# A gated graph network with residual norm: the last slot's candidate in token halves, and a changed ending

## What was changed

In the last slot the candidate is computed for tokens 0 to 255 into `ps_c`, then for tokens 256 to 511 into `ps_r`, each for both outputs; TensorE waits for the last part of `rh` ahead of both. Tanh, difference, product and sum go by the four parts. For both streams x, which still lies in `h0` in feature layout, is added to the state before the last step, so the last sum gives state plus x; the sums with `x_res` and its last loads go. Statistics of the last group are taken from PSUM. ScalarE normalises stream 0's group and half of stream 1's (as y = state * rstd + shift, with the shift from GpSimd), VectorE the other half. The last store is cut in two.

```diff
@@ sync: last iteration
-                if k in (3, 4):
+                if k in (3, 4) and not last:
                     load_x_res(i, k - 3, first)
...
+            sp.wait_ge(end_normed, 1)
+            sp.dma_start(out[GROUPS - 2]..., y[0][:, :, :]).then_inc(stored[0], 16)
+            for j, half in enumerate((slice(0, GB // 2), slice(GB // 2, GB))):
+                if j == 0:
+                    sp.wait_ge(end_normed, 2)
+                else:
+                    sp.wait_ge(norm_done, by_group(ITERS - 1, 0))
+                sp.dma_start(out[GROUPS - 1]...[:, half, :], y[1][:, half, :]).then_inc(stored[1], 16)
@@ tensor
+                if last and k == SLOTS - 1:
+                    pe.wait_ge(tanh_done, by_slot(*before(i, k), 1))
+                    pe.wait_ge(rh_lo_done, by_slot(i, k, 1))
+                    pe.wait_ge(r_sig, by_slot(i, k, 1))
+                    for ps, tokens in zip(END_PS, HALVES):
+                        for o in range(C):
+                            gate(ps, o, "w5", a, True, False, tokens)
+                        for o in range(C):
+                            gate(ps, o, "u5", rh, False, True, tokens).then_inc(c_done, 1)
+                    return
...
-                pe.wait_ge(end_h_done, j + 1)
+                pe.wait_ge(end_h_done, C * (j + 1))
@@ scalar: behind the last slot
+            for j, o in END_PARTS:
+                act.wait_ge(c_done, end_by(j, o))
+                nc.scalar.activation(cand[:, o, HALVES[j]], END_PS[j][:, o, HALVES[j]], ACT.Tanh,
+                                     bias=gate_bias[:, 2, o:o + 1]).then_inc(tanh_done, 1)
+            act.wait_ge(end_shift, 1)
+            act.wait_ge(stored[0], (ITERS - 1) * 16)
+            for b in range(GB):
+                ins = nc.scalar.activation(y[0][:, b, :].rearrange("p (c d) -> p c d", c=C), ytok[0][:, :, b, :],
+                                           ACT.Identity, bias=shift[:, 0, b:b + 1], scale=rstd[0][:, b:b + 1])
+            ins.then_inc(end_normed, 1)
+            act.wait_ge(end_shift, 2)
+            act.wait_ge(stored[1], (ITERS - 1) * 16)
+            for b in range(GB // 2):
+                ins = nc.scalar.activation(y[1][:, b, :], ps_a[:, 0, b * D:(b + 1) * D], ACT.Identity,
+                                           bias=shift[:, 1, b:b + 1], scale=rstd[1][:, b:b + 1])
+            ins.then_inc(end_normed, 1)
@@ vector
+                old = h_of(qk)
+                if t == T - 1 and isinstance(qi, int) and qi == ITERS - 1:
+                    dve.wait_ge(with_x, C)
+                    old = h0[s]
...
+            def add_x_before(s):
+                for c in range(C):
+                    nc.vector.tensor_tensor(h0[s][:, c, :], h[s][:, c, :], h0[s][:, c, :], ALU.add
+                                            ).then_inc(with_x, 1)
...
+                if k in (4, 5) and last:
+                    add_x_before(k - 4)
@@ vector: behind the last slot (all of the old ending goes)
+            def end_part(j, o):
+                t = HALVES[j]
+                dve.wait_ge(tanh_done, end_by(j, o))
+                nc.vector.tensor_tensor(cand[:, o, t], cand[:, o, t], h[1][:, o, t], ALU.subtract
+                                        ).then_inc(end_diff[j], 1)
+                dve.wait_ge(end_diff[j], o + 1)
+                nc.vector.tensor_tensor(cand[:, o, t], cand[:, o, t], z[:, o, t], ALU.mult
+                                        ).then_inc(end_step[j], 1)
+                dve.wait_ge(end_step[j], o + 1)
+                nc.vector.tensor_tensor(h[1][:, o, t], cand[:, o, t], h0[1][:, o, t], ALU.add
+                                        ).then_inc(end_h_done, 1)
+            def end_norm(n, s, batches, state):
+                for b in batches:
+                    ins = nc.vector.bn_stats(stats[s][:, b, :], state(b))
+                ins.then_inc(end_stats, 1)
+                dve.wait_ge(end_stats, n)
+                for b in batches:
+                    ins = nc.vector.bn_aggr(mean_var[s][:, b, :], stats[s][:, b, :])
+                ins.then_inc(end_var, 1)
+                dve.wait_ge(end_var, n)
+                some = slice(batches[0], batches[-1] + 1)
+                nc.vector.tensor_tensor(rstd[s][:, some], mean_var[s][:, some, 1], eps[:, some], ALU.add
+                                        ).then_inc(end_var_eps, 1)
+            for o in range(C):
+                end_part(0, o)
+            for c in range(C):
+                dve.wait_ge(ytok_in[0][c], ytok_in_by(ITERS - 1))
+            end_norm(1, 0, range(GB), lambda b: ytok[0][:, :, b, :])
+            for o in range(C):
+                end_part(1, o)
+            dve.wait_ge(end_t_done, 1)
+            end_norm(2, 1, range(GB // 2), y_in_psum)
+            dve.wait_ge(end_t_done, 2)
+            end_norm(3, 1, range(GB // 2, GB), y_in_psum)
+            dve.wait_ge(stored[1], (ITERS - 1) * 16)
+            dve.wait_ge(end_rstd, 3)
+            for b in range(GB // 2, GB):
+                ins = nc.vector.tensor_scalar(y[1][:, b, :], y_in_psum(b), mean_var[1][:, b, 0:1],
+                                              rstd[1][:, b:b + 1], ALU.subtract, ALU.mult)
+            ins.then_inc(norm_done, 1)
@@ gpsimd: the last iteration, out of the loop
+            for n, (s, some) in enumerate(((0, slice(0, GB)), (1, slice(0, GB // 2)), (1, slice(GB // 2, GB)))):
+                pool.wait_ge(end_var_eps, n + 1)
+                nc.gpsimd.tensor_tensor(rstd[s][:, some], rstd[s][:, some], minus_half[:, some], ALU.pow
+                                        ).then_inc(end_rstd, 1)
+                if n < 2:
+                    nc.gpsimd.tensor_tensor(shift[:, s, some], mean_var[s][:, some, 0], minus_one[:, some], ALU.mult
+                                            ).then_inc(end_minus_mean, 1)
+                    pool.wait_ge(end_rstd, n + 1)
+                    pool.wait_ge(end_minus_mean, n + 1)
+                    nc.gpsimd.tensor_tensor(shift[:, s, some], shift[:, s, some], rstd[s][:, some], ALU.mult
+                                            ).then_inc(end_shift, 1)
```

More of the change, by code:

```diff
@@ L51, in gated_graph_kernel @@
         eps = sb("eps", [P, GB])
+        minus_one = sb("minus_one", [P, GB])
         x_in = [sb(f"x_in{s}", [P, GB, D]) for s in range(STREAMS)]
@@ L68, in gated_graph_kernel @@
         rstd = [sb(f"rstd{s}", [P, GB]) for s in range(STREAMS)]
+        shift = sb("shift", [P, STREAMS, GB])
         a = sb("a", [P, 2, C, TOK], F32R)
@@ L116, in gated_graph_kernel @@
         feat_hi_done = sem("feat_hi_done")
+        end_normed = sem("end_normed")
         a_lo_done = sem("a_lo_done")
@@ L131, in gated_graph_kernel @@
         norm_done = sem("norm_done")
-        end_step = sem("end_step")
+        with_x = sem("with_x")
+        end_diff = [sem(f"end_diff{j}") for j in range(2)]
+        end_step = [sem(f"end_step{j}") for j in range(2)]
         end_h_done = sem("end_h_done")
-        end_y_done = sem("end_y_done")
+        end_stats = sem("end_stats")
+        end_var = sem("end_var")
+        end_var_eps = sem("end_var_eps")
         var_eps = sem("var_eps")
         rstd_ready = sem("rstd_ready")
+        end_rstd = sem("end_rstd")
+        end_minus_mean = sem("end_minus_mean")
+        end_shift = sem("end_shift")
         def by_slot(i, k, c):
@@ L174, in gated_graph_kernel, with end_by @@
         END = (ITERS - 1, SLOTS - 1)
+        HALVES = [slice(TOK // 2 * j, TOK // 2 * (j + 1)) for j in range(2)]
+        END_PS = (ps_c, ps_r)
+        END_PARTS = [(j, o) for j in range(2) for o in range(C)]
+        def end_by(j, o):
+            return by_slot(*END, 0) + C * j + o
         block = ctx.enter_context(nc.Block())
@@ L242, in _, with gate @@
                 slot(ITERS - 1, k, False, True)
[L243 to L246, removed]
+            sp.wait_ge(end_normed, 1)
+            sp.dma_start(out[GROUPS - 2].rearrange("p (b d) -> p b d", b=GB), y[0][:, :, :]).then_inc(stored[0], 16)
+            for j, half in enumerate((slice(0, GB // 2), slice(GB // 2, GB))):
[3 more added lines that the diff above has]
+                    sp.wait_ge(norm_done, by_group(ITERS - 1, 0))
+                sp.dma_start(out[GROUPS - 1].rearrange("p (b d) -> p b d", b=GB)[:, half, :], y[1][:, half, :]
+                             ).then_inc(stored[1], 16)
+            sp.wait_ge(stored[0], 16 * ITERS)
+            sp.wait_ge(stored[1], 16 * ITERS + 16)
         @block.tensor
         def _(pe):
-            def gate(ps, o, name, parts, begin, end):
+            def gate(ps, o, name, parts, begin, end, tokens=slice(0, TOK)):
                 last = None
@@ L253, in gate @@
                     for n, (w, d) in enumerate(PASSES):
-                        last = pe.matmul(ps[:, o, :], wt[name][:, w, c, o * P:(o + 1) * P],
-                                         parts[:, d, c, :],
+                        last = pe.matmul(ps[:, o, tokens], wt[name][:, w, c, o * P:(o + 1) * P],
```

(36 more changed lines are left out.)

## The program it belongs to

```python
h = x                                   # x: 128 x 128 x 256, adj: 128 x 128
for _ in range(3):
    a_in = einsum('nm,bmd->bnd', adj, h)
    a_out = einsum('nm,bmd->bnd', adj, h)
    av = concatenate([a_in, a_out], axis=-1)
    z = sigmoid(lin(av, w3) + lin(h, u3))
    r = sigmoid(lin(av, w4) + lin(h, u3))
    hv = tanh(lin(av, w5) + lin(r * h, u5))
    h = (1.0 - z) * h + z * hv
out = layernorm(x + h)                  # over the last axis, no gain or bias
```

## Where the time went without the edit

| what | before |
|---|---|
| median of the runs | 1545.95 us |
| profiled execution: its time / its span | 1546.33 us / 1544.5 us |
| TensorE matmul busy | 1520.2 us (98%) |
| VectorE busy | 1202.7 us (78%) |
| ScalarE busy | 838.5 us (54%) |
| GpSimd busy | 59.8 us (4%) |
| mean granted TensorE clock | 0.995 |
| TensorE's share of the chain that ended last | 96% |

### One profiled run, no edit

One profiled execution on the slowest core, in us unless ns is written; L12 is line 12 of the kernel. 1 busy time (PEld: TensorE's weight loads), 2 busy tenths in 40 slices (PEclk: granted clock), 3 DMA queues, 4 the chain that ended last, 5 costly groups with the idle time before them and its releaser, 6 DMA issues.

```text
span 1544.5 us, 21645 instructions
## 1 busy us (share of the span) xinstructions
PE 1520.2 (98%) x7304; PEld 1255.2 (81%) x7304; DVE 1202.7 (78%) x2159; ACT 838.5 (54%) x1346; POOL 59.8 (4%) x73
## 2 busy tenths in 40 slices
PE   8999999999999999999999999999999999999995
PEld 6888888888888888888888888888888888888884
DVE  6778878687786878778787787787878878687785
ACT  4555555555555555555555555555555555555552
POOL 0000000000000000000000000000000000000000
PEclk9999999999999999999999999999999999999998
DMA  4444544535354454534444444444453544535243
GB/s 155 106 92 99 128 104 109 122 86 144 83 120 111 101 130 95 125 99 106 118 107 124 102 116 110 107 117 107 101 121 96 130 101 111 120 91 140 56 92 99
DMA packets 521060, 169.21 MB, mean 110 GB/s; under 512 B 406608, under 2 KB 504016, under 8 KB 521040
## 3 DMA queue, kind: packets, MB, share of 16 engines
q1 hardware_dynamic: 520320, 167.38, 44.8%
q10 hardware_dynamic: 720, 1.58, 0.3%
HBM read 102.31 MB, written 66.58 MB: 109 GB/s over the span
## 4 chain that ended last, share of the span: by engine, by line
PE 96%; DVE 2%; DMA 1%; issue 0%; SPq 0%; POOL 0%; ACT 0%; DVEq 0%; POOLq 0%
PE ps_r L254 34%; PE ps_c L254 34%; PE ps_z L254 17%; PE ps_a L271 11%; DMA x_in<-x_tok 0%; DMA back<-turned 0%; SPq L211 0%; DVE stats L474 0%; DVE cand L433 0%; DVE y L466 0%; DVE cand L439 0%; DMA ytok<-back 0%; DVE y L485 0%; DVE a L403 0%; POOL rstd L609 0%
## 5 line engine op out<-in xcount | busy, mean ns | idle before, releaser
L433 DVE TENSOR_TENSOR cand<-cand,h 128x512 f32<-128x512 f32 x190 | 131.1, 690 | 253.7 <-ACT cand L339 253.7
L339 ACT ACTIVATE cand<-ps_c,gate_bias 128x512 f32<-128x512 f32 x192 | 132.0, 688 | 302.2 <-PE ps_c L254 302.2
L254 PE MATMUL ps_r<-feat,u_parts 128*128 128x512 f32 x1152 | 293.1, 403 | 0.0
L254 PE MATMUL ps_r<-a,w_parts 128*128 128x512 f32 x1152 | 284.5, 395 | 0.6 <-DVE a L403 0.6
L254 PE MATMUL ps_c<-a,w_parts 128*128 128x512 f32 x1152 | 284.3, 395 | 0.0
L254 PE MATMUL ps_z<-a,w_parts 128*128 128x512 f32 x1152 | 284.3, 395 | 0.0
L254 PE MATMUL ps_c<-rh,u_parts 128*128 128x512 f32 x1152 | 284.2, 395 | 0.0
L254 PEld LDWEIGHTS ps_r<-a,w_parts 128*128 128x128 f32 x1152 | 215.9, 187 | 53.6 <-DVE a L403 1.0
L254 PEld LDWEIGHTS ps_z<-a,w_parts 128*128 128x128 f32 x1152 | 215.9, 187 | 53.0
L254 PEld LDWEIGHTS ps_c<-a,w_parts 128*128 128x128 f32 x1152 | 216.0, 187 | 52.8
L254 PEld LDWEIGHTS ps_c<-rh,u_parts 128*128 128x128 f32 x1152 | 215.9, 187 | 52.9
(11 more groups left out here) (38 smaller groups left out, 1086.4 us busy)
## 6 DMA issues: line engine op xcount, KB each, us to landing
back<-turned SPq DMA_DIRECT2D x190, 256.0 KB, 2.6
tok<-back SPq DMA_DIRECT2D x512, 64.0 KB, 2.4
x_in<-x_tok SPq DMA_DIRECT2D x32, 512.0 KB, 3.9
x_res<-x_tok SPq DMA_DIRECT2D x32, 512.0 KB, 4.7
out<-y SPq DMA_DIRECT2D x32, 512.0 KB, 3.5
h<-x_feat SPq DMA_DIRECT2D x31, 512.0 KB, 4.2
ytok<-back SPq DMA_DIRECT2D x248, 64.0 KB, 2.4
raw_w<-w_t SPq DMA_DIRECT2D x2, 512.0 KB, 7.5
```

The lines of the kernel that those rows point to most:

```text
L254: last = pe.matmul(ps[:, o, :], wt[name][:, w, c, o * P:(o + 1) * P], parts[:, d, c, :], start=begin and c == 0 and n == 0, stop=end and c ...
L339: nc.scalar.activation(cand[:, o, :], ps_c[:, o, :], ACT.Tanh, bias=gate_bias[:, 2, o:o + 1]).then_inc(tanh_done, 1)
L433: nc.vector.tensor_tensor(cand[:, c, :], cand[:, c, :], h_of(q[1])[:, c, :], ALU.subtract).then_inc(diff_done, 1)
```

## On the chip

The edit saved 0.7% of the run time.

| what | before | after |
|---|---|---|
| median of six runs each | 1546.15 us | 1535.36 us (1535.0 to 1535.76) |
| ratio, 95% interval | | 0.993 (0.992 to 0.9939) |
| profiled execution: its time / its span | 1546.33 / 1544.5 us | 1535.0 / 1533.2 us |
| TensorE matmul busy | 1520.2 us | 1516.1 us |
| VectorE busy | 1202.7 us | 1199.6 us |

The kernel is 10.8 us faster. To see where, both traces are cut at the same event: the first matmul of the z gate, in the first slot and in the last. All that the change touches in the ending lies behind the second cut.

The account below looks back on a forecast made before the run. TensorE (98% busy) bounds the kernel, but a VectorE chain behind its last gate sets the end. The terms put the end at 1539.3 us, 5.2 us earlier than 1544.5; predicted 1540.8 us, range 1539.0 to 1542.4.

Parts of the forecast that it names:

- The main cause, the ending: Behind the last gate: a shorter VectorE chain ends the kernel at 1539.3 us, 5.2 us earlier than 1544.5.
- The step that failed: Loops ahead of the ending: no gain counted; running a little slower with moved buffers named only as a risk.
- The sum of the ending: Last slot: times laid out from the first candidate part at about 1523.6 us to the store's end at 1539.3.
- The first candidate part on VectorE: Start of VectorE's chain in the ending: the first part of the candidate arrives at about 1523.6 us.
- A dependent half-size operation with its handover: Candidate parts on VectorE: 0.5 us each, 12 of them 6.0 us, against 3.7 us for six unsplit ones.
- Statistics of stream 0: On VectorE between the two pairs of candidate parts: 1.41 plus 0.6 us, done at 1528.7 us.
- Both statistics of the last group: On VectorE behind the last two candidate parts, which end at 1531.7 us: done at 1534.0 us.
- the start of the last normalising: GpSimd serves three groups in line, with extra small operations on the first two; last root at about 1535.6 us.
- The last normalising: Behind the last root, ahead of the store: half of it leaves VectorE's chain, 0.7 us of normalising stays.
- The store of 256 KB: Last step of the ending: a store of 2.9 us puts the end at 1539.3 us.
- The half-wide matmuls: Candidate's second half on TensorE: ready before VectorE asks for it, even at 0.19 us for each matmul.
- The strongest way to the other side: Half-wide matmuls, PSUM activations, GpSimd queue about twice the estimate, loops slower: about 1546.5 us; chances 0.08 within 0.2%, 0.02 slower.

## Afterwards

### Why the forecast had the side right and the size wrong

Forecast were 1540.8 us, a gain of 5.2 us, all of it in the ending; the gain was 10.8 us, from 1546.15 to 1535.36 us. There are two causes, both shown by runs, and the forecast knew one.

- **The main cause, the ending: right in mechanism, 1.8 us too small.** From the last slot's z gate to the end, 27.48 us became 20.47 us. Before, VectorE waited for a transfer of stream 0's state, then summed, took statistics, waited for GpSimd's root and normalised, and reached the finished candidate late; after, it works from the first candidate part on and waits 0.88 us in all. Taken singly: with only the residual made early, the ending of the old kernel shrank by 2.1 us; with the candidate whole again, that of the new kernel grew by 1.5 us; with stream 0 normalised on VectorE again, by 2.5 us. If these parts simply add, 0.9 us are left for what was not run by itself: half of the last normalising on ScalarE, the store in halves, and VectorE taking two candidate parts ahead of stream 0's statistics.
- **The step that failed: that the loops, unchanged in code, give nothing, and if anything lose by moved buffers.** They gave 3.9 us (1500.60 to 1496.72 us from the first to the last z gate). A new tensor of 16 bytes a partition (32 with the allocator's rounding) ahead of the large ones moved `feat`, an operand that TensorE streams, from 32 bytes past a multiple of 64 to a multiple of 64, and the twelve matmuls that stream it went from 2.88 to 2.83 us a slot, in a kernel where TensorE is 98% of the span. Two unused tensors in the old code, which place all its buffers as the change does, took it to 1542.15 us with the same 1496.66 us of slots; the new code with its small tensors moved to the end of the allocation took 1539.02 us, with 1500.62 us of slots. With the first of the two unused tensors alone in the old code, `a` and `rh`, which TensorE streams as well, also start at multiples of 64, and the kernel took 1524.23 us against 1546.0: it was the places that the forecast had at nothing or at a small loss.
- **The sum of the ending, term by term.** The first candidate part on VectorE: forecast 6.6 us behind the z gate, measured 6.56. A dependent half-size operation with its handover: forecast 0.5 us, measured 0.42 us, or 2.5 us for the six of two parts (1519.29 to 1521.81) where 3.0 were put; over four parts this is 1.0 us. Statistics of stream 0: 2.1 us put, 1.9 measured. Both statistics of the last group: 2.3 us put, 2.5 measured (1526.25 to the end of the last small sum at 1528.78). From there to the start of the last normalising 1.6 us was put, because GpSimd was thought to be still busy with the group before; it was free at 1528.77, when VectorE's last small sum ended, and its root took 0.70 us for two columns, not the 1.0 us of four, so it was 0.9 us. The last normalising read PSUM: 1.00 us, not 0.7. The store of 256 KB landed in 2.1 us behind its issue, not 2.9: from the end of the normalising (1530.66) to the end of the span 2.5 us. The terms differ by 1.7 us in all, and the forecast's end (1539.3) is 0.1 us behind the sum of its own terms: together 1.8 us, and 5.2 and 1.8 are the 7.0 measured.
- **The half-wide matmuls** were thought harmless even at 0.19 us each. They took 0.12 us (twelve from 1517.77 to 1519.21), so the halves cost TensorE next to nothing, apart from the 0.56 us that it stood for the last rh.
- **The strongest way to the other side** (half-wide matmuls, ScalarE's activations that read PSUM and GpSimd's queue at twice their price, slower loops, 1546.5 us) did not come true in any part. Two activations that read PSUM took 1.02 us, half of the 2.08 us of four that read SBUF, GpSimd's queue was free in time, and moved buffers worked the other way. Dearer from PSUM were VectorE's operations: its half of the last normalising took 1.00 us where 0.7 was put.

### What to carry to other kernels

Before summing an ending, cut both traces at an event ahead of the change: what differs ahead of the cut is not the doing of the code behind it, but can be that of a tensor which the change adds. In a kernel that TensorE bounds, look early where its moving (streamed) fp32r operands start in SBUF, and try another place; here one unused tensor of 16 bytes a partition, placed ahead of them, took 21.8 us off the old kernel, twice the 10.8 us of the change. That is one kernel and two offsets, not a rule for all. In an ending, put first what is ready first and hangs on no transfer, and give work that waits for a third engine to an idle one.

### What the runs showed of the hardware

- Matmuls of 128x512 fp32r, back to back with their weight loads and at a granted clock of 1.00, are 229 ns apart with the moving operand at a multiple of 64 bytes and 233 ns apart with it 32 bytes past one (2.75 and 2.80 us for twelve). This is read from the groups on `a` and `rh`, whose quick places were multiples of 64 and not of 128. For `feat` the twelve took 2.88 us at 32 past a multiple of 64 and 2.83 or 2.86 us, in two kernels, at one and the same multiple of 64, so the place of the streamed operand is not all that counts. Other offsets, other types and the place of the weights were not tried, and why it is so is open. Sixteen fp32 matmuls of 128x128 kept 1.70 us when their stationary operand moved by 32 bytes. "SBUF — State Buffer" of the Trainium skill, under "Operand start alignment", tells which starts are legal and says of its own measurements that they timed nothing; these runs add that two legal starts differ in speed.
- "TensorE: Matmul & The Clock Gate" of the Trainium skill, under "Wait — 56ns, not 53.3ns?", gives 215.7 ns from start to start for 512 columns at 2.4 GHz. No stream here was that quick: 229 ns is the best mean of twelve on `a` or `rh`, and these are pairs of a weight load and a matmul.
- On VectorE, two statistics over 128x256 read from PSUM took 0.76 us, four from SBUF 1.40 us; two normalisings from PSUM 1.00 us, four from SBUF 1.38 us. On ScalarE, two normalisings from PSUM took 1.02 us and four from SBUF, read in another order, 2.08 us.
- GpSimd's power over 128x2 took 0.70 us and over 128x4 1.01 to 1.12 us: half the columns saved about a third of the time.
